# Attention over four images: another order of work behind the last scores

**Profiler page.** How to read it: one execution, slowest core, us unless ns; L and a number is a source line. 1 busy time by engine, 2 the same in 40 slices (tenths; PEclk the granted TensorE clock), 3 DMA queues, 4 the chain that set the end, 5 groups by cost and what they waited for, 6 DMA issues and landing times.

```text
span 212.1 us, 3212 instructions
## 1 busy us (share of the span) xinstructions
PE 185.2 (87%) x1272; PEld 56.5 (27%) x1272; DVE 168.9 (80%) x176; ACT 155.0 (73%) x181; POOL 7.2 (3%) x15
## 2 busy tenths in 40 slices
PE   4897999999999999999999999999999899984200
PEld 4742312225122221252222222332221222221100
DVE  1677999678999977688989885899879847976675
ACT  2155888878798778887798788887888886842163
POOL 3100230000000000000020000000000000000000
PEclk9999999999999999999999999999999999999555
DMA  6880000000000010001000100004000400150027
GB/s 192 311 338 3 0 0 0 3 2 27 28 2 2 2 53 0 0 5 50 0 0 5 39 12 3 2 10 145 0 2 2 152 1 2 57 185 11 3 89 307
DMA packets 6859, 10.82 MB, mean 51 GB/s; under 512 B 2748, under 2 KB 3260, under 8 KB 6844
## 3 DMA queue, kind: packets, MB, share of 16 engines
q1 hardware_dynamic: 6012, 10.35, 13.5%
q10 hardware_dynamic: 832, 0.26, 0.5%
HBM read 6.29 MB, written 4.25 MB: 50 GB/s over the span
## 4 chain that ended last, share of the span: by engine, by line
issue 46%; PE 40%; ACT 6%; DVE 6%; POOL 2%; POOLq 0%; DVEq 0%
PE ps_s L461 17%; PE ps_o L477 9%; ACT probs L350 5%; PE ps_x L433 4%; DVE y_sb L878 3%; PE ps_x L441 2%; PE ps_s L412 2%; PE ps_s L433 1%; PE ps_x L486 1%; DVE acc L746 1%; PE ps_x L448 1%; POOL r L288 1%; PE ps_x L426 1%; PE ps_s L441 0%; PE ps_o L433 0%
## 5 line engine op out<-in xcount | busy, mean ns | idle before, releaser
L350 ACT ACTIVATE probs<-ps_s 128x1024 f32<-128x1024 f32 x128 | 124.1, 1021 | 28.0 <-PE ps_s L461 28.0
L746 DVE TENSOR_TENSOR acc<-acc,probs 128x2048 f32<-128x2048 f32 x46 | 105.2, 2286 | 12.4 <-ACT probs L350 12.0
L461 PE MATMUL ps_s<-qk 32*128 32x512 f32 x512 | 73.0, 639 | 5.7 <-ACT probs L350 2.8
L477 PE MATMUL ps_o<-probs,v_T 128*32 128x512 f32 x512 | 68.0, 604 | 0.0
L461 PEld LDWEIGHTS ps_s<-qk 32*128 32x128 f32 x512 | 20.2, 183 | 51.2 <-ACT probs L350 27.9
L746 DVE TENSOR_TENSOR acc<-probs 128x2048 f32<-128x2048 f32 x8 | 18.3, 2292 | 12.2 <-ACT probs L350 12.2
L477 PEld LDWEIGHTS ps_o<-probs,v_T 128*32 128x32 f32 x512 | 10.3, 108 | 48.2 <-issue 23.9
L663 DVE BATCH_NORM_STATS2 stats<-x_sb 128x6 f32<-128x512 f32 x16 | 10.2, 681 | 4.6 <-DMA x_sb<-in_x 4.6
L433 PE MATMUL ps_x<-xn,w_T 128*128 128x512 f32 x24 | 13.5, 645 | 0.0
L486 PE MATMUL ps_x<-acc,ones 128*32 128x512 f32 x64 | 8.4, 593 | 0.6 <-DVE acc L746 0.6
L403 ACT ACTIVATE y_sb<-y_sb,bn 128x512 f32<-128x512 f32 x8 | 5.8, 802 | 4.2 <-DVE bn L874 4.2
(11 more groups left out here) (80 smaller groups left out, 71.6 us busy)
## 6 DMA issues: line engine op xcount, KB each, us to landing
x_sb<-in_x SPq DMA_DIRECT2D x7, 512.0 KB, 8.8
out<-x_sb SPq DMA_DIRECT2D x4, 512.0 KB, 6.7
out<-y_sb SPq DMA_DIRECT2D x8, 256.0 KB, 2.0
rec<-rec_d SPq DMA_DIRECT2D x7, 256.0 KB
x_sb<-in_x SPq DMA_DIRECT2D x2, 256.0 KB, 3.6
w_rows<-in_L_conv_w_qkv ACTq DMA_DIRECT2D x1, 192.0 KB, 3.8
sums_c<-sums SPq DMA_DIRECT2D x8, 8.0 KB
rec_d<-rec_c SPq DMA_DIRECT2D x7, 8.0 KB, 1.4
```

Source lines behind the costliest of these rows:

```text
L350: nc.scalar.activation(probs[:, s % RING, 2 * p:2 * p + 2], ps_s[:, (2 * s + p) % PAIRS], ACT.Exp, scale=SCALE).then_inc(exp_done, 1)
L461: made = nc.tensor.matmul(ps_s[:, (2 * s + h // 2) % PAIRS, h % 2], qk[rows, b % 2, 1, m * P:(m + 1) * P], qk[rows, b % 2, 0, n * BANK:(n ...
L477: made = nc.tensor.matmul(ps_o[rows], v_T[:, b % 2, m, rows], probs[:, s % RING, h], start=(m == 0), stop=(m == MC - 1))
L746: nc.vector.tensor_tensor(acc[:, n], old, probs[:, s % RING], ALU.add).then_inc(add_done, 1)
```

**Timings so far.**

| what | value |
|---|---|
| time, median of 3 runs | 214.29 us (214.25 to 215.81) |
| the profiled execution's own time | 213.82 us |
| its span | 212.1 us |
| PE busy | 185.2 us (87%) |
| DVE busy | 168.9 us (80%) |
| ACT busy | 155.0 us (73%) |
| POOL busy | 7.2 us (3%) |
| granted PE clock, last three of 40 slices (from 196.2 us) | 5 tenths (before: 9) |

**Reference program.**

```python
# x: (4, 256, 32, 32) f32; B=4 images, 4 heads of 32 channels, N=1024 positions
v = group_norm(x, 32 groups, eps=1e-5)
q, k, vv = split(w_qkv @ v[:, :128])            # 1x1 convolutions
attn = softmax(q^T k * 32**-0.5)                # 1024 x 1024 for each image and head
o = w_proj @ (attn @ vv)                        # (4, 128, 1024)
o = (o - mean) * rsqrt(var + 1e-5) * gamma + beta   # per channel, over images and positions
out = x + concat(o, v[:, 128:])
```

**Modification.** For the last tile the additions on VectorE stop after step 5 instead of 6 (the tile before it, in the same image, gets the full seven additions), and the last two steps are summed directly by TensorE. These sums go in two halves of 256 columns into two banks, ahead of the last two weighings. VectorE takes the reciprocals from the banks; ScalarE copies the sums out for the range check. The last tile's quotient has a buffer of its own (o_last). The last statistics are read from the bank. The range check moves from VectorE to GpSimd, its count gives 128 columns, and ScalarE makes the flag from them by two Sign operations. VectorE makes the batch factors ahead of the read of the flag, and makes them again where the flag is set; the Newton step is folded into fewer operations. SyncE waits for a broadcast of reciprocals before it issues stores of the second half of the channels.

```diff
@@ -27,7 +27,7 @@
 RING = 8
 PAIRS = 3
 ADDED = 8
-ADDED_LAST = 7
+ADDED_LAST = 6
 def conv_attention(nc: bass.Bass, x, w_qkv, w_proj, gamma, beta, out):
...
@@ -90,8 +90,10 @@
         rec = sb("rec", [P, BANK])
         o_raw = sb("o_raw", [P, BANK])
         o_n = sb("o_n", [P, BANK])
-        in_range = sb("in_range", [P, 2, B * NH * SC])
-        all_in_range = sb("all_in_range", [P, 1])
+        o_last = sb("o_last", [P, BANK])
+        rec_last = sb("rec_last", [P, BANK])
+        in_range = sb("in_range", [P, 3, B * NH * SC])
+        bad = sb("bad", [1, B * NH * SC + 1])
         with_max = sb("with_max", [1, 1], I32)
         row = sb("row", [P, 4])
         y_sb = sb("y_sb", [P, B * NH, BANK])
...
@@ -170,19 +179,23 @@
         res_ready = sem("res_ready")
         out_sent = sem("out_sent")
+        LAST_COLS = [slice(i * BANK // PIECES, (i + 1) * BANK // PIECES) for i in range(PIECES)]
+        LAST_SUMS = (ps_x[:, 0:BANK // PIECES], ps_s[:, 2, 0, 0:BANK // PIECES])
+        last_f = B * NH - 1
         block = ctx.enter_context(nc.Block())
         def wait(eng, semaphore, value):
             if value > 0:
                 eng.wait_ge(semaphore, value)
-        def added(b):
-            return ADDED_LAST if b == B - 1 else ADDED
+        def added(b, n):
+            return ADDED_LAST if b == B - 1 and n == NH - 1 else ADDED
         def adds_before(b, n):
-            return b * (NH * ADDS) + n * (added(b) - 1)
+            return (b * NH + n) * ADDS
         def qk_steps(b):
...
@@ -253,6 +266,8 @@
                 spread_reciprocals(f)
                 if f >= 4:
+                    wait(sp, rec_in, (f + 1) * DMA)
                     for b in ((f - 4,) if f < B * NH - 2 else (B - 2, B - 1)):
                         wait(sp, skip_done, b + 1)
                         sp.dma_start(out_d[b, 1], x_sb[:, 1, b]).then_inc(out_sent, DMA)
...
@@ -289,8 +304,25 @@
             for i in range(3):
                 reciprocal_roots(i)
-            pool.wait_ge(bn_var, 1)
-            nc.gpsimd.tensor_tensor(bn[:, 1:2], bn[:, 0:1], half[:, 0:1], ALU.pow).then_inc(bn_pow, 1)
+            pool.wait_ge(rec_done, last_f)
+            pool.wait_ge(sums_in, B * NH * DMA)
+            nc.gpsimd.tensor_copy(sums_all[:, last_f], sums_c[:, last_f % NH]).then_inc(range_parts, 1)
+            pool.wait_ge(range_parts, 1)
+            flat = sums_all[:].rearrange("p f e -> p (f e)")
+            nc.gpsimd.tensor_scalar(in_range[:, 0], flat, LEAST, None, ALU.is_ge).then_inc(range_parts, 1)
+            nc.gpsimd.tensor_scalar(in_range[:, 1], flat, MOST, None, ALU.is_le).then_inc(range_parts, 1)
+            pool.wait_ge(range_parts, 3)
+            nc.gpsimd.tensor_tensor(in_range[:, 2], in_range[:, 0], in_range[:, 1], ALU.mult).then_inc(range_known, 1)
+            def bn_root(times):
+                pool.wait_ge(bn_var, times)
+                nc.gpsimd.tensor_tensor(bn[:, 1:2], bn[:, 0:1], half[:, 0:1], ALU.pow).then_inc(bn_pow, 1)
+            bn_root(1)
+            with pool.If(needs_maxima(pool)):
+                bn_root(2)
         @block.scalar
         def _(act):
...
@@ -342,7 +374,7 @@
                     wait(act, pv_done, s - (RING - 1))
                     image, step = divmod(s - RING, STEPS)
                     n, m = divmod(step, MC)
-                    if m < added(image):
+                    if m < added(image, n):
                         wait(act, add_done, adds_before(image, n) + max(m, 1))
                     else:
                         wait(act, sums_done, image * NH + n + 1)
...
@@ -374,10 +406,22 @@
                         if g - 1 in v_steps(b):
                             take_v(b + 1, v_steps(b).index(g - 1), ps_x[:])
-            take_sums(B * NH - 1)
-            take_y(B * NH - 2, ps_s[:, 2, 0])
-            act.wait_ge(proj_done, B * NH - 1 + PIECES)
-            nc.scalar.copy(y_sb[:, B * NH - 1, :], ps_s[:, 2, 1]).then_inc(y_ready, 1)
+            wait(act, sums_in, last_f * DMA)
+            act.wait_ge(last_sums, 2)
+            nc.scalar.copy(sums[:, LAST_COLS[1]], LAST_SUMS[1]).then_inc(last_sums_second, 1)
+            act.wait_ge(last_rec, 1)
+            nc.scalar.copy(sums[:, LAST_COLS[0]], LAST_SUMS[0]).then_inc(sums_taken, 1)
+            act.wait_ge(last_sums_second, 1)
+            take_y(last_f - 1, ps_s[:, 2, 1])
+            act.wait_ge(stats_taken, 1)
+            nc.scalar.copy(y_sb[:, last_f, :], ps_s[:, 0, 0]).then_inc(y_ready, 1)
+            act.wait_ge(count_done, 1)
+            nc.scalar.activation(bad[:, 0:B * NH * SC], ps_s[0:1, 1, 0, 0:B * NH * SC], ACT.Sign, bias=1.0,
+                                 scale=-1.0 / P, accum_out=bad[:, B * NH * SC:]).then_inc(bad_known, 1)
+            act.wait_ge(bad_known, 1)
+            nc.scalar.activation(with_max[:], bad[:, B * NH * SC:], ACT.Sign).then_inc(flag_ready, 1)
             with act.If(needs_maxima(act)):
                 with act.Fori(0, B) as b:
...
@@ -397,6 +441,7 @@
                         nc.scalar.copy(o_chunk, ps_o[:, 0:P]).then_inc(full_o, 1)
                         act.wait_ge(full_proj, i + 1)
                         nc.scalar.copy(y_rows[:, b, bass.ts(c, P)], ps_x[:, 0:P]).then_inc(full_y, 1)
+                act.wait_ge(bn_ready, 2)
             act.wait_ge(bn_ready, 1)
             for f in range(B * NH):
...
@@ -478,30 +523,20 @@
                                             start=(m == 0), stop=(m == MC - 1))
                 made.then_inc(pv_done, 1)
-            def sum_added(b, n, stop):
-                wait(pe, add_done, adds_before(b, n) + (added(b) - 1))
+            def sum_up(b, n):
+                wait(pe, add_done, adds_before(b, n) + (added(b, n) - 1))
                 for h in range(HEADS):
-                    made = nc.tensor.matmul(ps_x[h * D:(h + 1) * D], ones[:], acc[:, n, h], start=True, stop=stop)
+                    made = nc.tensor.matmul(ps_x[h * D:(h + 1) * D], ones[:], acc[:, n, h], start=True, stop=True)
+                made.then_inc(sums_done, 1)
+            def last_part(src, cols, dst, start, stop):
+                for h in range(HEADS):
+                    made = nc.tensor.matmul(dst[h * D:(h + 1) * D], ones[:], src[:, h, cols], start=start, stop=stop)
                 return made
-            def sum_directly(b, n):
-                s = b * STEPS + n * MC + (MC - 1)
-                wait(pe, exp_done, s * 2 + 2)
-                for h in range(HEADS):
-                    made = nc.tensor.matmul(ps_x[h * D:(h + 1) * D], ones[:], probs[:, s % RING, h], start=False,
-                                            stop=True)
-                return made
-            def sum_up(b, n):
-                made = sum_added(b, n, stop=(added(b) == MC))
-                if added(b) < MC:
-                    made = sum_directly(b, n)
-                made.then_inc(sums_done, 1)
             for j in range(2):
                 group_means(0, j)
...
@@ -530,7 +565,7 @@
                         qk_taken(pe, 0, 3)
                         v_taken(pe, 0, 0)
                     scores(s + 1)
-                if s:
+                if s and s < B * STEPS - 1:
                     weigh(s - 1)
                 if b == 0 and g in (1, 2):
...
@@ -585,20 +620,31 @@
                         qk_taken(pe, 1, 3)
                     make_v(b + 1, n, ps_x)
-            wait(pe, sums_taken, B * NH - 1)
-            sum_added(B - 1, NH - 1, stop=False)
-            sum_directly(B - 1, NH - 1).then_inc(sums_done, 1)
+            wait(pe, sums_taken, last_f)
+            steps = range(B * STEPS - (MC - ADDED_LAST), B * STEPS)
+            for s in steps:
+                wait(pe, exp_done, s * 2 + 2)
+                for i in range(PIECES):
+                    made = last_part(probs[:, s % RING], LAST_COLS[i], LAST_SUMS[i], s == steps[0], s == steps[-1])
+                    if s == steps[-1]:
+                        made.then_inc(last_sums, 1)
+                if s == steps[0]:
+                    wait(pe, add_done, adds_before(B - 1, NH - 1) + (ADDED_LAST - 1))
+                    for i in range(PIECES):
+                        last_part(acc[:, NH - 1], LAST_COLS[i], LAST_SUMS[i], False, False)
+            weigh(B * STEPS - 2)
             weigh(B * STEPS - 1)
-            project(B * NH - 2, ps_s[:, 2, 0])
-            for i in range(PIECES):
-                cols = slice(i * BANK // PIECES, (i + 1) * BANK // PIECES)
-                wait(pe, o_ready, B * NH + i)
-                nc.tensor.matmul(ps_s[:, 2, 1, cols], w_T[:, 3, :], o_n[:, cols], start=True,
+            project(last_f - 1, ps_s[:, 2, 1])
+            for i, cols in enumerate(LAST_COLS):
+                wait(pe, o_ready, last_f + i + 1)
+                nc.tensor.matmul(ps_s[:, 0, 0, cols], w_T[:, 3, :], o_last[:, cols], start=True,
                                  stop=True).then_inc(proj_done, 1)
             pe.wait_ge(range_known, 1)
```

(69 more changed lines are left out.)

**Estimate beforehand.** One serial chain, not an engine, was taken to bound the end. Statistics 4.5 us and factors 5.0 us earlier, with the flag ending last by a little, gave 4.5 us of gain: 209.8 us, range 208.6 to 211.5.

**After the run.** Faster: a run takes 2.6% less time than it did.

The changed kernel takes 208.78 us (median of 4 runs, 208.40 to 209.82) against 214.37 us of the kernel before in the same comparison: a ratio of 0.9735, 95% interval 0.9693 to 0.9776, or 5.6 us less.

What follows compares the result with a forecast made beforehand.

Steps and rivals of the forecast that it cites:

- First reciprocal: Last tile's reciprocals on VectorE: first half of the sums ready at 189.9 instead of 192.75 for the first reciprocal.
- The way to the statistics: From first reciprocal to last statistics: same 4.39 us, last projection starts at 194.3, statistics end near 195.8, 4.5 us earlier.
- The clock step: Last projection on PE: at the faster clock its second half takes an estimated 0.7 us instead of 1.22.
- Statistics straight from the bank: Last statistics read from the bank without ScalarE's copy ahead; they end near 195.8, 4.5 us earlier.
- Factors: Batch factors behind the last statistics: three small links fewer save 0.5 us, so factors come at 198.1, 5.0 us earlier.
- The flag ends last by a little: Range check ahead of ScalarE's use of the factors: flag at 198 to 199, so 4.5 us of gain is taken.
- the way to a slower time: Sums' transfer behind two 512 KB stores (6.7 us), GpSimd operations 1.66 us each: flag about 207, time about 218; slower 0.03.

**Why the prediction was right, and what it missed.**

The measured 208.78 us lie within the range given (208.6 to 211.5), close to its lower end; 4.5 us of gain were forecast and 5.6 came. That it lies inside is in part luck: the trace gained 0.86 us ahead of the last exponential and 1.0 us behind it beyond the forecast, which by estimate would have made about 207.9 us (209.8 less both), below the range. A later start took some of it back: in the profiled execution the first exponential began at 15.62 us, while in the kernel before and in five variants with the changed kernel's start it began at 14.10 to 15.07. Two of these variants, whose end was 0.82 and 0.40 us longer in their traces, took the same time, 208.81 and 208.75 us.

**The main cause.** The end of this kernel is one serial chain. The change gained because the last tile's reciprocals no longer wait for the projection of the tile before, and because the batch factors no longer wait for the flag of the range check. With the first wait put back alone the kernel took 212.08 us, with the second 210.49 us; with both, the stretch from the end of the last exponential to the end was 24.20 us, against 23.71 before the change and 18.22 after it, and the time 213.97 us against 214.57. Counted along the range check, the first reciprocal came 3.14 us earlier and ScalarE used the factors 0.97 us behind the written flag instead of 4.48; between the two the check itself, in its new form, took 7.10 us instead of 5.91. With both waits back this longer check (7.61 us) cost more than the shorter way behind the flag (3.20 us) saved. The freed buffers do not carry their part alone: with buffers of its own for the last tile, and nothing else, the kernel before gained 1.04 us only in that stretch, because the reciprocal then stopped at the last weighing, whose wait stood ahead of it too.

**First reciprocal.** The prediction had it 1.5 us behind the last exponential instead of 4.36, from passes of 1.07 us and the free PE. It came at 1.22. This step held, though its sum does not come out as written: 187.3 and three passes of 1.07 us make 190.5, not 189.9. In the trace of after the half passes start 0.43 us apart, and from the first of them (187.89) to the reciprocal (190.30) it is 2.41 us. The new order of sums and weighings is only a part of it: with the old order put back alone the reciprocal came at 1.99 us. SyncE's wait ahead of its stores may have a part that no run separates: VectorE divides the tile before at 188.71, 0.37 us ahead of the end of the last exponential, where before the change it did so, when the broadcast of the reciprocals had landed, at 189.45, 1.06 us behind it. As late as that, by estimate from these rows, the division (0.69 us) would have held the first reciprocal back until 1.75 us.

**The way to the statistics.** The prediction kept the old 4.39 us from the first reciprocal to the last projection (to its second half; the first half had started 2.27 us behind the reciprocal) and took the faster clock for the projection; statistics were to end 4.5 us earlier and ended 5.11 us earlier. The clock step held: both halves of the last projection took 1.13 us at a granted clock of 1.00, where before the second half alone (197.14 to 198.36) took 1.22 us, at 0.50 from 197.00 to 198.40. The size was off by 0.6 us: 0.29 us from the earlier first reciprocal, and 0.26 us because it was 4.83 us from there to the end of the last projection, not the 4.39 and 0.7 us that the prediction put together.

**Statistics straight from the bank.** The prediction let the statistics follow the projection at once by this. They did, and the distance shrank by 1.20 us, but with the copy by ScalarE put back alone the stretch grew by 0.40 us only. In the kernel before the copy was done at 198.98, 0.62 us behind the projection, and the statistics had then waited another 0.62 us for the read of the flag, to 199.60, 0.94 us behind the written flag. So half of the distance was the copy and half the flag.

**Factors.** Three small links fewer were to save 0.5 us; from the end of the statistics to the factors it is 2.19 us instead of 2.82, 0.63 us less. Held.

**The flag ends last by a little.** Held: the factors were ready at 198.06 and ScalarE began at 198.37, behind the read of the flag. The prediction had allowed 0.5 us for this, and 0.31 came; in the times of before ScalarE began at 197.68, ahead of the 198 to 199 estimated. The four GpSimd operations, whose price no row of before showed, took 0.20, 0.54, 0.53 and 0.45 us, and the transfer of the sums 1.98 us. The two stores of 512 KB, issued at 188.70, were out of its way: the DMA engines were fully busy (share 1.02) from 190 to 192 us and idle (0.00) from 192.50 to 193.00, and the transfer was issued at 192.49. So the way to a slower time (1.66 us for each operation and 6.7 us for the transfer) did not open.

**The term that was missing.** The prediction counted nothing ahead of the last exponential. The tile before the last lost its direct sum, and that took 0.86 us: 15.31 us instead of 16.17 from ScalarE's copy of that tile's o to the last exponential, of which 3.02 instead of 3.88 to the start of the scores behind its sums, and 15.30 to 15.31 in every trace in which VectorE makes all seven additions of that tile. From the first exponential's start to the last one's end it is 174.29 us in the two traces with the direct sum and 173.43 to 173.46 in the six without. This and the 1.0 us by which the stretch behind it came out shorter than forecast (5.49 us gained, not 4.5) make a gain larger than the predicted one. The profiled execution hides a part, since its first exponential began 1.52 us later.

**What to carry to other kernels.**

A serial end is shortened by asking of each wait whether its instruction needs it at all: a buffer shared with the tile before, or a copy and a wait placed ahead of a reciprocal that needs neither, cost more here than the order of the work: 1.02 us of the first reciprocal's start for the buffer and 1.35 us for the copy and the wait, taken between two variants that differ in some more parts, against 0.77 us. Two chains of like length (a check with its flag, the factors of the result) belong side by side; then the longer check, moved to a slower engine, costs only what sticks out, 0.31 us here. Where the chains stand one behind the other, a longer check counts in full: with both waits back, 1.28 us saved behind the flag were lost to a check that took 1.70 us more, and the end was 0.49 us longer than before the change.

**What the runs showed of the hardware.**

- Acting on a flag in SBUF took about a microsecond: in the changed kernel ScalarE's sequencer took 0.47 us for the load, and 0.97 us passed from the written flag to its next operation; on VectorE, with the factors put back behind the flag, it was 1.00 us.
- With the reciprocals made to wait for the projection of the tile before, PE was without work for 3.74 us, and the projection behind it took 2.07 us instead of 1.13, at a granted clock of 0.50 (1.2 GHz) instead of 1.00 (2.4 GHz). The page "TensorE: Matmul & The Clock Gate" of the Trainium skill says in "What's actually happening" that the throttled state is the default and activity lifts it; this agrees.
- A reciprocal of 128x256 took 1.76 us on VectorE, a multiplication of the same shape 0.42 us in the kernel before. The page "VectorE: DVE Perf Modes" of the Trainium skill, in "First, the fixed hardware budget", says that the reciprocal runs as an iterative division with a repeat count of 8; that agrees with a dearer operation.
- The start moves from one execution to the next: the first exponential began between 14.10 and 15.62 us in eight profiled executions whose start is the same code. In the latest of them the first operation on the weights waited for a transfer, as the timeline of after shows:

```profile
7.48 0.66 PE L463 MATMUL ps_o<-ident,w_rows 128*128 128x128 f32 x4 [1.05 <-DMA w_rows<-in_L_conv_w_proj]
```

Differences of half a microsecond are therefore read from the end of the last exponential and not from the span.
